# Edge stage of a graph network: one-hots by edge from ScalarE's squares instead of TensorE's transposes

### Which function is being tuned?

```python
kw = rel_apply(k_j, etype, Watt)
a = (kw * q_i).sum(-1) * pri[:, etype].T / SQRT_D      # q_i = q[dst]
amax = jax.ops.segment_max(a, dst, num_segments=n)
ex = jnp.exp(a - amax[dst])
den = jax.ops.segment_sum(ex, dst, num_segments=n)
alpha = ex / (den[dst] + 1e-16)
m = rel_apply(v_j, etype, Wmsg)
agg = jax.ops.segment_sum(alpha[..., None] * m, dst, num_segments=n)
```

### What was edited?

ScalarE makes `hot` itself. A new table `rank` holds every edge's rank by partition. For each tile ScalarE computes the square of (rank - column) with one Square over 128 columns (`gaps`), and then, once per batch, 1 - square through a Relu over the whole batch (`hots`), which leaves 1 where the rank is the column and 0 elsewhere. The gaps stand where the copies stood in ScalarE's step, but for the middle batch and not the newest; `hots` stands before the flags. The transposes and their PSUM banks go. The spreads and the sums get three banks each instead of two, and `hot` two buffers instead of three.

```diff
@@ edge_tables: ScalarE and TensorE, once, ahead of the layers
+                act.wait_ge(s["rank_ps"], 1)
+                nc.scalar.activation(tiles_of(tab["rank"][:, :]), ps_t[1][:, 0:K7, 0:Q], ACT.Copy).then_inc(s["rank_t"], 1)
...
+                pe.wait_ge(s["lows"], 1)
+                for k in range(K7):
+                    last = t.transpose(ps_t[1][:, k, 0:Q], rank[:, k * P:(k + 1) * P], c["ident"][0:Q, 0:Q])
+                last.then_inc(s["rank_ps"], 1)
@@ edge_stage: buffers
-        hot = [sb(f"hot{j}", [P, G, P]) for j in range(U)]
+        hot = [sb(f"hot{u}", [P, G, P]) for u in range(2)]
...
-        ps_q = [pb(f"ps_q{u}", [P, FOUR, D]) for u in range(2)]
-        ps_hot = [pb(f"ps_hot{u}", [P, FOUR, P]) for u in range(2)]
-        ps_sum = [pb(f"ps_sum{u}", [P, FOUR, P]) for u in range(2)]
+        ps_q = [pb(f"ps_q{u}", [P, FOUR, D]) for u in range(BANKS)]
+        ps_sum = [pb(f"ps_sum{u}", [P, FOUR, P]) for u in range(BANKS)]
@@ VectorE, one_hot
-                        dve.wait_ge(s["turned_ps"], GROUP[b - 1])
@@ ScalarE
-                def turned(b, k):
-                    four, q = FOURS[b][k], GROUP[b] + k
-                    act.wait_ge(s["turned_ps"], q + 1)
-                    a.activation(hot[b % U][:, four[0]:four[-1] + 1, :], ps_hot[q % 2][:, 0:len(four), :], ACT.Copy).then_inc(s["turned"], 1)
+                def gaps(b, k):
+                    if k == 0 and b >= 2:
+                        act.wait_ge(s["sums"], GROUP[b - 1])
+                    for g in FOURS[b][k]:
+                        at = FIRST[b] + g
+                        a.activation(hot[b % 2][:, g, :], c["row"][:, :], ACT.Square, bias=tab["rank"][:, at:at + 1], scale=-1.0).then_inc(s["gap"], 1)
+
+                def hots(b):
+                    n = SIZES[b]
+                    act.wait_ge(s["gap"], FIRST[b + 1])
+                    of = hot[b % 2][:, 0:n, :].rearrange("p g r -> p (g r)")
+                    a.activation(of, of,
+                                 ACT.Relu, bias=c["ones"][:, 0:1], scale=-1.0).then_inc(s["hot"], 1)
@@ ScalarE, step
-                    if has(new, 0):
-                        turned(new, 0)
+                    if has(mid, 0):
+                        gaps(mid, 0)
...
-                    if has(new, 1):
-                        turned(new, 1)
+                    if has(mid, 1):
+                        gaps(mid, 1)
                     if has(old, 2):
                         means(old, 2)
-                    if has(new, 2):
-                        turned(new, 2)
+                    if has(mid, 2):
+                        gaps(mid, 2)
...
                     if has(old, 3):
                         means(old, 3)
-                    if has(new, 3):
-                        turned(new, 3)
+                    if has(mid, 3):
+                        gaps(mid, 3)
+                    if mid is not None:
+                        hots(mid)
                     if new is not None:
                         flags(new)
@@ TensorE, sums
-                        pe.wait_ge(s["turned"], GROUP[b + 1])
-                    if q >= 2:
-                        pe.wait_ge(s["joined"], UNTIL[q - 2])
+                        pe.wait_ge(s["hot"], b + 1)
+                    if q >= BANKS:
+                        pe.wait_ge(s["joined"], UNTIL[q - BANKS])
@@ TensorE, turn (and its four calls in the step)
-                def turn(b, k):
-                    q = GROUP[b] + k
-                    if q >= 2:
-                        pe.wait_ge(s["turned"], q - 1)
-                    for n, g in enumerate(FOURS[b][k]):
-                        ins = t.transpose(ps_hot[q % 2][:, n, :], hot_t[b % 2][:, g, :], c["ident"][:, :])
-                    ins.then_inc(s["turned_ps"], 1)
@@ TensorE, spread
-                    if q >= 2:
-                        pe.wait_ge(s["prod"], q - 1)
+                    if q >= BANKS:
+                        pe.wait_ge(s["prod"], q - BANKS + 1)
```

More of the change, by code:

```diff
@@ L1140 @@
 FOUR = 4
+BANKS = 3
 EDGE_TILES = -(-E // P)
@@ L1178, in edge_stage @@
         scale = [sb(f"scale{u}", [P, 2, G]) for u in range(2)]
-        gained = [sb(f"gained{u}", [P, FOUR]) for u in range(2)]
-        ps_q = [pb(f"ps_q{u}", [P, FOUR, D]) for u in range(2)]
-        ps_hot = [pb(f"ps_hot{u}", [P, FOUR, P]) for u in range(2)]
-        ps_sum = [pb(f"ps_sum{u}", [P, FOUR, P]) for u in range(2)]
+        gained = [sb(f"gained{u}", [P, FOUR]) for u in range(BANKS)]
+        ps_q = [pb(f"ps_q{u}", [P, FOUR, D]) for u in range(BANKS)]
+        ps_sum = [pb(f"ps_sum{u}", [P, FOUR, P]) for u in range(BANKS)]
         ps_a, ps_b = pb("ps_a", [P, 512]), pb("ps_b", [P, 512])
@@ L1268, in products @@
                     dve.wait_ge(s["spread"], GROUP[b] + k + 1)
-                    v.tensor_tensor(half, half, ps_q[(GROUP[b] + k) % 2][:, 0:len(four), :], ALU.mult).then_inc(s["prod"], 1)
+                    v.tensor_tensor(half, half, ps_q[(GROUP[b] + k) % BANKS][:, 0:len(four), :], ALU.mult).then_inc(s["prod"], 1)
                 def scores(b):
@@ L1344, in gains @@
                     dve.wait_ge(s["sums"], q + 1)
-                    if q >= 2:
-                        dve.wait_ge(s["joined"], UNTIL[q - 2])
-                    v.tensor_tensor(gained[q % 2][:, 0:len(four)], ps_sum[q % 2][:, 0:len(four), 0], scale[b % 2][:, 1, four[0]:four[-1] + 1],
+                    if q >= BANKS:
+                        dve.wait_ge(s["joined"], UNTIL[q - BANKS])
+                    v.tensor_tensor(gained[q % BANKS][:, 0:len(four)], ps_sum[q % BANKS][:, 0:len(four), 0], scale[b % 2][:, 1, four[0]:four[-1] + 1],
                                     ALU.mult).then_inc(s["gained"], 1)
@@ L1412, in means @@
                             act.wait_ge(s["copied"], tile)
-                        a.activation(acc[:, bass.ds(w + 1, P - 1)], ps_sum[q % 2][:, n, 1:P], ACT.Copy).then_inc(s["copied"], 1)
+                        a.activation(acc[:, bass.ds(w + 1, P - 1)], ps_sum[q % BANKS][:, n, 1:P], ACT.Copy).then_inc(s["copied"], 1)
                         if tile > 0:
@@ L1416, in means @@
                         at = acc[:, bass.ds(w, 1)]
-                        a.activation(at, at, ACT.Identity, scale=scale[b % 2][:, 0, g:g + 1], bias=gained[q % 2][:, n:n + 1]).then_inc(s["joined"], 1)
-                def turned(b, k):
-                    four, q = FOURS[b][k], GROUP[b] + k
-                    act.wait_ge(s["turned_ps"], q + 1)
-                    a.activation(hot[b % U][:, four[0]:four[-1] + 1, :], ps_hot[q % 2][:, 0:len(four), :], ACT.Copy).then_inc(s["turned"], 1)
+                        a.activation(at, at, ACT.Identity, scale=scale[b % 2][:, 0, g:g + 1], bias=gained[q % BANKS][:, n:n + 1]).then_inc(s["joined"], 1)
+                def gaps(b, k):
[10 more added lines that the diff above has]
+                                 ACT.Relu, bias=c["ones"][:, 0:1], scale=-1.0).then_inc(s["hot"], 1)
                 def flags(b):
@@ L1473, in sums @@
                         pe.wait_ge(s["message"], b + 1)
-                        pe.wait_ge(s["turned"], GROUP[b + 1])
-                    if q >= 2:
-                        pe.wait_ge(s["joined"], UNTIL[q - 2])
+                        pe.wait_ge(s["hot"], b + 1)
+                    if q >= BANKS:
+                        pe.wait_ge(s["joined"], UNTIL[q - BANKS])
                     for n, g in enumerate(FOURS[b][k]):
-                        ins = t.matmul(ps_sum[q % 2][:, n, :], rows[b % U][:, g, D:2 * D], hot[b % U][:, g, :], start=True, stop=True)
+                        ins = t.matmul(ps_sum[q % BANKS][:, n, :], rows[b % U][:, g, D:2 * D], hot[b % 2][:, g, :], start=True, stop=True)
                     ins.then_inc(s["sums"], 1)
-                def turn(b, k):
-                    q = GROUP[b] + k
-                    if q >= 2:
-                        pe.wait_ge(s["turned"], q - 1)
-                    for n, g in enumerate(FOURS[b][k]):
-                        ins = t.transpose(ps_hot[q % 2][:, n, :], hot_t[b % 2][:, g, :], c["ident"][:, :])
-                    ins.then_inc(s["turned_ps"], 1)
                 def spread(b, k):
@@ L1493, in spread @@
                         pe.wait_ge(s["hot_t"], b + 1)
-                    if q >= 2:
-                        pe.wait_ge(s["prod"], q - 1)
+                    if q >= BANKS:
+                        pe.wait_ge(s["prod"], q - BANKS + 1)
                     for n, g in enumerate(FOURS[b][k]):
-                        ins = t.matmul(ps_q[q % 2][:, n, :], hot_t[b % 2][:, g, :], qw[b % 2][:, g, :], start=True, stop=True)
+                        ins = t.matmul(ps_q[q % BANKS][:, n, :], hot_t[b % 2][:, g, :], qw[b % 2][:, g, :], start=True, stop=True)
                     ins.then_inc(s["spread"], 1)
@@ L1512, in step @@
                         sums(old, 0)
-                    if has(new, 0):
-                        turn(new, 0)
                     if has(new, 2):
@@ L1518, in step @@
```

(7 more changed lines are left out.)

### What does the profiler show before the change?

How to read it: one execution, slowest core, us unless ns; L and a number is a source line. 1 busy time by engine, 2 the same in 40 slices (tenths; PEclk the granted TensorE clock), 3 DMA queues, 4 the chain that set the end, 5 groups by cost and what they waited for, 6 DMA issues and landing times. The chain is left out here.

```text
span 2794.9 us, 52570 instructions
## 1 busy us (share of the span) xinstructions
PE 1848.4 (66%) x12592; PEld 1612.5 (58%) x12592; DVE 2134.7 (76%) x5508; ACT 1494.9 (53%) x5149; POOL 1947.4 (70%) x2030
## 2 busy tenths in 40 slices
PE   1967646666666666766577656666766667666566
PEld 1855446665666656666455446665666656666444
DVE  7977667777877777777578667777777777777587
ACT  0037625555555555555577625555555555555555
POOL 2636677777777777777277677777777777777276
PEclk8579978888888888888699978878788887888655
DMA  5538886666666666665277776666666666665411
GB/s 135 90 144 355 318 231 184 185 185 185 184 185 184 185 182 183 188 183 165 70 266 274 287 212 184 185 185 185 184 185 185 184 185 185 184 184 163 124 47 37
DMA packets 386067, 513.11 MB, mean 184 GB/s; under 512 B 74933, under 2 KB 297835, under 8 KB 373268
## 3 DMA queue, kind: packets, MB, share of 16 engines
q0 software_dynamic: 101952, 328.62, 38.1%
q1 hardware_dynamic: 274712, 179.39, 21.9%
q10 hardware_dynamic: 9104, 1.86, 0.4%
HBM read 382.63 MB, written 142.96 MB: 188 GB/s over the span
## 5 line engine op out<-in xcount | busy, mean ns | idle before, releaser
L1243 POOL DMA_INDIRECT g_rows<-node_kv,edge_key_sb x1564 | 1484.1, 949 | 483.2 <-issue 458.3
L1413 ACT ACTIVATE acc<-g_ps_sum 128x127 f32 x1564 | 416.3, 266 | 575.5 <-DVE g_gained L1347 444.0
L1497 PE MATMUL g_ps_q<-g_qw,g_hot_t 128*128 128x128 f32 x3128 | 521.9, 315 | 165.2 <-DVE g_rows L1269 113.0
L1417 ACT ACTIVATE acc<-acc,g_gained,g_scale x1564 | 601.4, 385 | 3.1 <-issue 2.6
L1497 PEld LDWEIGHTS g_ps_q<-g_qw,g_hot_t 128*128 128x128 f32 x3128 | 470.6, 227 | 192.6 <-DVE g_rows L1269 112.1
L1478 PE MATMUL g_ps_sum<-g_hot,g_rows 128*128 128x128 f32 x3128 | 572.5, 340 | 7.4 <-ACT acc L1417 7.4
L1478 PEld LDWEIGHTS g_ps_sum<-g_hot,g_rows 128*128 128x128 f32 x3128 | 533.3, 254 | 11.2 <-ACT acc L1417 6.2
L1269 DVE TENSOR_TENSOR g_rows<-g_rows,g_ps_q 128x512 f32<-128x512 f32 (+1 forms) x446 | 264.2, 610 | 347.3 <-DMA g_rows<-node_kv,edge_key_sb 322.2
L1486 PE MATMUL g_ps_hot<-ident,g_hot_t 128*128 128x128 f32 x1564 | 303.0, 321 | 0.1
L1524 PE MATMUL g_ps_a<-g_ends,head_of_row 112*8 112x56 f32 x224 | 33.6, 240 | 370.6 <-DVE g_alpha L1304 370.6
L1422 ACT ACTIVATE g_hot<-g_ps_hot 128x512 f32<-128x512 f32 (+1 forms) x446 | 232.9, 523 | 56.8 <-PE g_ps_hot L1486 56.8
(11 more groups left out here) (248 smaller groups left out, 3086.8 us busy)
## 6 DMA issues: line engine op xcount, KB each, us to landing
g_qw<-node_q SPq DMA_DIRECT2D x1564, 64.0 KB
g_rank_row<-edge_rank SPq DMA_DIRECT2D x110, 448.0 KB
g_rows<-node_kv,edge_key_sb POOLq DMA_INDIRECT x1564
node_agg<-n_agg SPq DMA_DIRECT2D x24, 256.0 KB, 2.3
node_rows<-node_x SPq DMA_DIRECT2D x2, 1792.0 KB
node_q<-l_blank_q SPq DMA_DIRECT2D x1, 3200.0 KB
node_q<-n_q_sb,node_slot POOLq DMA_INDIRECT x112, 4.2
node_kv<-n_kv,node_id POOLq DMA_INDIRECT x112, 5.0
```

The lines of the kernel that those rows point to most:

```text
L1243: g_.indirect_dma_start(out=rows[b % U][:, g, :], out_offset=None, in_=scratch["kv"][:, :], in_offset=bass.IndirectOffsetOnAxis(ap=tab["ke ...
L1413: a.activation(acc[:, bass.ds(w + 1, P - 1)], ps_sum[q % 2][:, n, 1:P], ACT.Copy).then_inc(s["copied"], 1)
L1417: a.activation(at, at, ACT.Identity, scale=scale[b % 2][:, 0, g:g + 1], bias=gained[q % 2][:, n:n + 1]).then_inc(s["joined"], 1)
L1497: ins = t.matmul(ps_q[q % 2][:, n, :], hot_t[b % 2][:, g, :], qw[b % 2][:, g, :], start=True, stop=True)
```

### How fast was the old version?

| | before |
|---|---|
| median of 3 runs | 2799.29 us (2798.31 to 2799.65) |
| the profiled execution's own time, and its span | 2796.95 us, 2794.9 us |
| PE (TensorE matmul) busy | 1848.4 us, 66% |
| PEld (weight load) busy | 1612.5 us, 58% |
| DVE (VectorE) busy | 2134.7 us, 76% |
| ACT (ScalarE) busy | 1494.9 us, 53% |
| POOL (GpSimd) busy | 1947.4 us, 70% |
| granted TensorE clock, mean | 0.805 of full speed |

### What was predicted before the run?

GpSimd's gathers bound a batch at 17.54 us; the 16.44 us loop of waits plus 3.0 us of ScalarE work makes 19.5, 1.9 over. Some 110 batches add 210 us: 3010 us, range 2930 to 3080.

### Did it help?

The kernel now needs 8.7% more time.

The changed kernel takes 3042.1 us (3039.84 to 3045.15), the kernel before 2797.9 us (2796.5 to 2801.33), each the median of 8 runs. The ratio is 1.0872, 95% interval 1.086 to 1.0884. The profiled execution has a span of 3041.2 us, against 2794.9 us.

The account below looks back on a forecast made before the run.

Parts of the forecast that it names:

- GpSimd's gathers as the pace before: Edge stage: gathers run back to back at 1.253 us each, so a batch of 14 can't be shorter than 17.54 us.
- The size of the added work: ScalarE behind VectorE's third gain: six Squares about 1.7 us, Relu about 2.0, less copies of 0.48 and 0.26; together +3.0 us.
- The Relu's term: ScalarE ahead of the flags: 1792 elements at 0.94 ns, plus bias and the wait for the last Square, about 2.0 us.
- The step length and the sum: Edge-stage loop: 16.44 us before, +3.0 us added, 19.5 us a batch; 1.9 over the gathers' pace, +210 us over some 110 batches.
- TensorE's transposes are off the path, and taking them out buys nothing: TensorE in the edge stage: it has slack, so removing the transposes was to gain no time.
- The flags as the one thing that holds VectorE: VectorE's first scan of a batch waits for the flags, last in ScalarE's step; no separate size given.
- The other ways: ScalarE: faster Square and Relu from SBUF keep 2800 us (within 0.2%: 5%); another function table for Square, far slower, no separate chance.

### Why was the prediction right?

The prediction said 3010 us, 2930 to 3080, and slower; the time is 3042.1 us, 32 us above the forecast.

**The main cause.** ScalarE got about 3 us more to do between VectorE's third gain of a step (a small product of sums and scales that ScalarE's means wait for) and the flags that VectorE's next step starts from. That closes a loop of waits: scan, VectorE's run to the third gain, means, Squares, Relu, flags, scan. Before the change it took about 16.4 us and had 1.1 us to spare under the 17.5 us that GpSimd's 14 gathers need; after it, it takes 19.6 us on the mean and sets the step. With the last six Squares and the Relu moved ahead of the third group of means, where ScalarE idled 2.3 us a step, the same work took 2799.7 us against 2794.0 us for the kernel before. With 2.7 us of useless ScalarE work between the third gain and the flags of the old kernel, it took 2997.2 us.

**GpSimd's gathers as the pace before: right.** They took 1.253 us each without a pause. After the change they wait 2.3 us a batch for the sums, as was forecast, and in the kernel with the work moved ahead they run at the old pace again (161 in 200 us, and 160 before).

**The size of the added work: right within 0.2 us.** The stretch from third gain to the end of the flags was to grow by 3.0 us: six Squares of 0.29 us each from start to start and 2.0 us for the Relu and its wait, less two copies of 0.48 and 0.26 us. It went from 4.61 us (1007.22 to 1011.83) to 7.43 us (1021.66 to 1029.09), by 2.8 us. The Squares were as forecast: four in a row take 1.26 us, of which the last is 0.39 long, so 0.29 us from start to start. The Relu's term was too large: it starts 0.71 us behind the start of the last two Squares, 0.13 more than their 0.58, and the flags start 1.69 us behind it, so 1.8 us and not 2.0. The Trainium skill, "ScalarE: Activation LUTs", section "What ACT_TABLE_LOAD costs", has about 280 ns + 0.833 ns a column for an activation with a bias column, less 93 ns of overlap when they follow each other. By that rule, as an estimate, a Square is 387 ns and the Relu 1773 ns; the trace agrees, with 385 and 1783 ns.

**The step length and the sum: right mechanism, and part of the closeness is luck.** 19.5 us was forecast, 1.9 above the old pace. Measured from first to last scan of a layer, the steps take 19.6 us on the mean against 17.5 us, 2.15 us more, 237 us over 110 steps; some 9 us more lie at the ends of the layers. Two misses stand against each other in the 19.5. ScalarE's part was 0.2 us too large. And TensorE's first sums (the first groups of a step's weighted sums, which VectorE's first gain reads) were not in the sum at all: they start when the Relu ends, take 2.0 us at the lower clock, and hold VectorE's first gain for 0.33 us, which so comes 1.64 us behind the scan and not 1.21. Of 19 steps of the changed kernel (713.73 to 1088.38 us) 17 have this wait and take 19.68 to 19.92 us; the two without it take 19.36 and 19.46. In the old kernel with useless ScalarE work, where no sums wait for that work, nearly every step takes 19.24 us. By these rows the first sums are worth some 40 us of the 244 (an estimate: 0.4 us in nine of ten of 110 steps).

**"TensorE's transposes are off the path, and taking them out buys nothing": off the path they were, but the sign was missed.** Taking them out costs a little, by way of the first sums. The granted clock falls from 0.83 to 0.66 in the first layer's edge stage. With dead transposes put back into the changed kernel the clock between 900 and 1100 us is 0.80, the first sums take 1.13 us in about half of the steps, and those steps take 19.25 to 19.50 us, while the others of the same run take 19.65 to 19.78. That kernel took 3028.5 us: 234.5 us above the kernel before, where the changed kernel has 244.2 us, and 12.5 us less on the same chip than the changed kernel with its flags moved ahead, which was itself no faster (247.1 us above).

**The flags as the one thing that holds VectorE: incomplete.** The same late Relu also holds the first sums and so the first gain. With the flags alone moved ahead of the means the kernel took 3041.0 us, none faster: the scan was free, and the gain behind it waited 5.2 us. The forecast suffered little, since the two waits end within about 0.4 us of each other.

**The other ways were not taken.** Square and Relu, which read SBUF and not PSUM, might have run at a fraction of the copies' time; they ran at the same speed, 1.69 us from start to start for 1792 columns against 0.48 us for 512, 0.94 ns a column in both. Square might have needed another function table than Exp; it didn't: table loads are 62 in both traces. By the Trainium skill, "ScalarE: Activation LUTs", section "Table sets: the hidden batching unit", relu, copy, identity and the like are in every set, beside one costly function such as exp; that the loads did not grow agrees with it for the Relu. They did not grow for the 1564 Squares either.

What stays open: the 10 us of the dead transposes are a difference between two comparisons, as the changed kernel was not timed beside that kernel on one chip, and the intervals of the two ratios to the kernel before touch (1.0824 to 1.086, and 1.086 to 1.0884). And the kernel with the work moved ahead is still 5.7 us (0.2%) above the kernel before. No run tells what part the added rank table, the shorter slack or something else has in it.

### What carries over to other kernels?

When engines take the pieces of a pipelined step in a fixed order, work added to an engine that is half idle costs next to nothing in one place of its order and its full length in another. Follow the loop from the first wait of a step through every engine back to the same wait, compare its length with the pace of the bottleneck, and put new work where that engine idles ahead of its last input, not behind it. If moving one consumer of a late result frees nothing, look for a second one that hangs on the same result.

### What was not expected of the hardware?

TensorE ran slower with less to do. The same matmuls of the spreads (two records for each tile) took 308 ns each before and 401 ns in the changed kernel, which has no transposes, at a mean granted clock of 0.84 and 0.66 between 900 and 1100 us. With dead transposes put back the clock was 0.80 there. The groups before and after:

```profile
L1497 PE MATMUL g_ps_q<-g_qw,g_hot_t 128*128 128x128 f32 x324 | 52.4, 308 | 12.1 <-DVE g_rows L1269 11.8 <-issue 0.3
L1505 PE MATMUL g_ps_q<-g_qw,g_hot_t 128*128 128x128 f32 x280 | 64.2, 401 | 0.0
```

The clock moves inside a step between its two levels, 2.4 GHz (1.00) and 1.2 GHz (0.50). Stretches of the changed kernel (length; busy time of PE, PEld, DVE, ACT and POOL; granted clock, DMA share, GB/s):

```profile
1009.30:1011.00 1.70, 1.70 (x9) 1.70 (x10) 1.20 (x4) 0.35 (x3) 0.00 (x0) 0.55 0.26 77
1010.80:1012.70 1.90, 1.90 (x11) 1.90 (x10) 1.79 (x5) 0.57 (x3) 1.07 (x2) 0.50 0.00 0
1012.70:1013.70 1.00, 1.00 (x9) 0.88 (x7) 1.00 (x1) 1.00 (x6) 0.82 (x1) 0.90 0.46 131
1016.20:1017.20 1.00, 1.00 (x6) 0.90 (x7) 0.61 (x4) 0.96 (x5) 0.72 (x1) 0.55 0.77 240
1021.20:1022.30 1.10, 1.10 (x9) 0.95 (x8) 1.10 (x4) 0.37 (x2) 0.81 (x1) 1.00 0.76 205
1024.10:1026.00 1.90, 1.90 (x9) 1.61 (x8) 0.69 (x1) 1.90 (x9) 1.60 (x2) 0.50 0.75 200
```

TensorE sat idle for 2.85 us ahead of 1009.23 and for 2.41 us ahead of 1016.18, and the stretches that begin after those waits run mostly at 1.2 GHz; the clock is back at 0.90 in the stretch from 1012.70 and at 1.00 in the one from 1021.20, after stretches of work. From 1024.10, after another 1.49 us of idling, it is 0.50 again. The Trainium skill, "TensorE: Matmul & The Clock Gate", section "What's actually happening", says that the throttled level is the default and that activity releases it; the trace agrees on the activity, as TensorE was busy without a pause from 1009.23 to 1013.77, at 0.55 and 0.50 first and at 0.90 then.

Two things go with a lower clock here. Between 900 and 1100 us it is 0.84 in the kernel before, 0.81 where the old kernel has useless ScalarE work and so a longer step, 0.75 where the transposes are gone at the old step length, and 0.66 in the changed kernel, which has both. The kernel at 0.75, with the last Squares and the Relu moved ahead, still keeps GpSimd's pace: here the lower clock costs only where a matmul lies in the loop.
